# Five head tiles instead of six on the early rows of expert 0

## The chip, the cores and the metric

The kernel runs on one core of a Trainium2 chip. The metric is the device time of one launch in microseconds (us); three runs of the kernel before the change took 1330.22, 1332.2 and 1335.81 us, median 1332.2. The engines are named as in the profile: PE is TensorE (PEld its weight loads), DVE is VectorE, ACT is ScalarE, POOL is GpSimd, SP is SyncE; a q behind an engine's name is its instruction queue.

## What is computed

Input x is 32 x 256 tokens of width 256, 8192 tokens in all. First cross attention with 16 heads against a context of the same shape, added to x; then a mixture of 8 experts with low-rank additions, of which each token uses its two best.

```python
x = x + xattn(layernorm(x), ctx, ctx, wq, bq, wk, bk, wv, bv, wo, bo)   # 16 heads of 16
xf = layernorm(x)
scores = softmax(xf @ Wg.T);  weights, experts = top_k(scores, 2)       # 8 experts
h1 = xf @ (W1 + B1 A1).T + b1;  h3 = xf @ (W3 + B3 A3).T + b3           # width 512
y_e = (silu(h1) * h3) @ (W2 + B2 A2).T + b2
x = x + sum over the two experts of weight * y_e
```

The inputs are drawn from a fixed seed. The router's choices, worked out from the reference's formulas and inputs, send these numbers of rows to the experts 0 to 7: 1738, 2380, 1557, 1948, 2298, 2196, 2186, 2081 (16384 rows, two for each token). By blocks of 512 tokens, expert 0 gets 75, 60, 136, 54, 299, 94, 74, 88, 85, 110, 67, 100, 124, 60, 90 and 222 rows; the first thirteen blocks together give it 1366.

## The kernel before

The work has two stages. The attention stage goes through 16 blocks of 512 tokens (NB = 16). For each block the router picks two experts for each token, DVE works out a slot for each pick, and POOL scatters the normalized token with its gate weights into the DRAM buffer `rows`, where each expert has a region. Eight indirect DMAs scatter one block (`scatter(p, i)`, line 581, DMA at line 584).

The expert stage takes the rows of each expert in tiles of 256 rows (FT). A tile T of expert e runs on PE as `turn` (four transpositions of its rows, line 1550, done during the tile before), four `hidden` products m = 0 to 3 (line 80 to 82, three matmuls each time) and eight `output` products. ACT makes the silu (line 1653, `gated`), the high halves and the scaled output `y_out` (line 1688, `outer`); DVE makes the product of the gated branch (line 1735, `product`), the low halves (line 1741), the low half of the transposed rows (line 1720) and the sum `y_sum` (line 1799). POOL adds the 256 output rows to the output tensor by two indirect DMAs with accumulation (`send(T)`, DMA at line 1528). Each DMA is preceded by a tiny operation on POOL (line 1527 or 574) that holds it back.

The rows of a tile are known only when the router has finished the last block: a table made on DVE says where the tiles of each expert begin. So that PE need not wait for it, the first HEAD = 6 tiles are head tiles: they take the first 6 x 256 rows of expert 0 at fixed addresses, loaded after the first thirteen blocks have been scattered (`load_head`). If fewer rows are there by then, the rest of the head tiles is padding: `head_end` is the smaller of HEAD * 256 and the number of rows that expert 0 had after thirteen blocks, and the table later begins expert 0's further tiles at `head_end`. After the head tiles come the tiles of the table: for each expert but 0 six early tiles in straight code, in which the weights of the next expert are also merged (`update` on PE, `add` and `weights_low` on DVE, `weights_high` on ACT), and then a loop over its remaining tiles (`later_tiles`, line 1407). Before each expert every engine loads that expert's tile bounds from the table (`bounds`). For expert 0 there is only the loop; its head tiles merge the weights of expert 1.

The rest of the last block's work is interleaved with the head tiles through `chain(T, at)` on each engine, where at is the place in tile T: 0 to 3 behind the products m = 0 to 3, and 4 behind the low half of m = 3. On DVE the router's slots come at (2, 4) (`assign`), and the table in three parts: `count_tiles` (lines 1260 to 1269) at (3, 1), `begin_tiles` (1274 to 1281) at (3, 2), `place_tiles` (1286 to 1299) at (3, 4).

POOL's order around the change is written out by hand: `send(1)`; the last scatter of block 14; then, once the slots of block 15 are known, its scatters 0 to 2; `send(2)`; its scatters 3 to 7; `send(3)`; the further sends.

All POOL DMAs count up one semaphore for the output rows, `y_scattered`. At the end of tile T, `keep_token` on DVE (line 1760) waits until everything up to and including `send(T - 1)` has landed, since it overwrites the token numbers that those DMAs use; the two y_sum of the tile stand behind it in DVE's order, and on ACT y_out of tile T waits for them, with the silu of the next tile behind it.

SP waits for the table, then copies the tile rows into a register-readable row (line 1493), writes two blocks of padding behind the rows of experts 0 and 1 (line 1442), waits for these, for the copied table and for all scatters, loads the rows of tile HEAD (`load_rows`, line 1450), writes the padding of experts 2 to 7, and goes on with the tiles of the table.

Of the kernel before, what the change touches and what calls it, by code (L numbers as in the profile page):

```python
# [27 lines left out]
EXPERTS = 8  # L28
# [5 lines left out]
TT = TOK // P  # L34
# [6 lines left out]
EARLY = UNITS  # L41
# [5 lines left out]
NB = 16  # L47
# [21 lines left out]
LAST_SCATTERS = (16, 18, 20, 22, 24, 26, 28, 30)  # L69
WARM = dict(begin=20, keys=28, rows=20, slot=2, tail=4)  # L70
MERGES = {12: 0, 15: 1, 18: 2, 21: 3, 24: 4, 27: 5}
HEAD = EARLY
HALVED = ("turn", "max", "keys", "queries", "heads", "norm")


# [25 lines left out]
def program(nc, dram):  # L101

    with ExitStack() as ctx:
# [33 lines left out]
        for n in ("a", "r"):  # L137
# [117 lines left out]
                for p in HOMES for h in range(2)]  # L255
# [3 lines left out]
        vals_f = [vals[k][:].rearrange("p c h d -> p (c h d)") for k in range(RING)]  # L259
        xn_f = xn[:].rearrange("p a d -> p (a d)")  # L260
        head_rows = [t.rearrange("p (n d) -> p n d", d=D)[:, FA * h:FA * h + FA]
                     for t in (vals_f[0], vals_f[1], xn_f) for h in range(2)]
        last_use = [max(n for b, n in place.values() if b == k) + 1 for k in range(BANKS)]
        ex = experts(dram, sb, sem, dict(
            w=[w0, stack[2][:].rearrange("p s h t -> p (s h t)")[:, 0:2 * UNITS * 512].rearrange("p (h n) -> p h n", h=2)],
# [49 lines left out]
        def _(sp):  # L315
# [83 lines left out]
            def load_head():  # L399
# [6 lines left out]
                sp.wait_ge(pv_done, 4 * (2 * NB - 2))  # L406
                for T in range(HEAD):
                    sp.dma_start(head_rows[T], dram["rows"][FT * T:FT * T + FT, 0:D].rearrange("(n p) d -> p n d", p=P))\
# [96 lines left out]
        def _(pool):  # L505
# [76 lines left out]
            def scatter(p, i):  # L582
                k = p % 2
                pool.indirect_dma_start(  # L584
                    out=dram["rows"], out_offset=bass.IndirectOffsetOnAxis(ap=slot[k][:, i:i + 1], axis=0),
                    in_=row[k][:, i // 2, :], in_offset=None).then_inc(scattered[k], 16)
# [47 lines left out]
            pause(0, 7)  # L634
            scatter(NB - 2, 7)
            slots_known(NB - 1)
            for i in range(3):
                scatter(NB - 1, i)
            send(2)
            for i in range(3, 2 * TT):  # L640
                scatter(NB - 1, i)
            send(3)
            for T in range(4, HEAD):
                send(T)
# [392 lines left out]
        def _(dve):  # L1037
# [122 lines left out]
            def assign(fill):  # L1160

                p, out = fill[1], of(fill)
                dve.wait_ge(*ready(fill))
                done(dve.tensor_tensor(place_f[:], by_expert(out[:, 0:TT * EXPERTS]),
                                       taken[:, 0:EXPERTS].unsqueeze(1).to_broadcast([P, TT, EXPERTS]), ALU.add), p, 10)
                dve.tensor_tensor(taken[:, 0:EXPERTS], out[:, TT * EXPERTS:(TT + 1) * EXPERTS],
                                  taken[:, 0:EXPERTS], ALU.add).then_inc(free(fill)[0], 1)
                done(dve.tensor_tensor(picked[:], picks[:], place_f[:].unsqueeze(2).to_broadcast(
                    [P, TT, 2, EXPERTS]), ALU.mult), p, 11)
                done(dve.tensor_reduce(slot_f[:], picked[:], AX_X, ALU.add), p, 12)  # L1170
                done(dve.tensor_copy(slot[p % 2][:], slot_f[:].rearrange("p a n -> p (a n)")), p, 13)
                dve.sem_inc(slots_ready, 1)
# [132 lines left out]
            def chain(T, at):  # L1305

                if (T, at) == (0, 0):
                    divide(("sums", last, 3))
                if (T, at) == (0, 2):
                    low(("heads", last, 1))  # L1310
                if (T, at) == (0, 4):
                    output(("out", last, 1))
                if (T, at) == (1, 0):
                    dve.wait_ge(*free(("out", last, 1)))
                    moments("r", last, range(2, TT), False, True)
                    scales("r", last)
                if (T, at) == (1, 3):
                    low(("norm", last, 0))
                if (T, at) == (1, 4):
                    low(("norm", last, 1))  # L1320
                if (T, at) == (2, 0):
                    shift(("gate", last, 0))
                if (T, at) == (2, 1):
                    pick(last)
                if (T, at) == (2, 3):
                    weigh(last)
                if (T, at) == (2, 4):
                    assign(("rank", last, 0))
                if (T, at) == (3, 1):
                    count_tiles()  # L1330
                if (T, at) == (3, 2):
                    begin_tiles()
                if (T, at) == (3, 4):
                    place_tiles()

            for T in range(HEAD):
# [14 lines left out]
def experts(dram, sb, sem, at):  # L1351
# [55 lines left out]
    def later_tiles(engine, early_tile, tile):  # L1407

        engine.wait_ge(table_ready, 3)
        for e in range(EXPERTS):  # L1410
            first, last = bounds(engine, e)
            if e:
                for n in range(EARLY):
                    early_tile(first + n, e, n)
            with engine.Fori(first + EARLY, last) as T:
                tile(T, e)

# [19 lines left out]
    def sync_program(sp):  # L1437
# [43 lines left out]
        def early_rows(T, e, n):  # L1481
            if (e, n) == (1, 0):
                sp.wait_ge(padded, 16 * (EXPERTS - 2))
            load_rows(T + 1)
            if e + 2 < EXPERTS:
                if n == 0:
                    load_lora(e + 2)
                load_unit(e + 2, n)
# [420 lines left out]
```

## Time and profile before

| | |
|---|---|
| median of three runs | 1332.2 us |
| the profiled execution: time, span | 1331.41 us, 1329.6 us |
| PE busy | 1266.7 us, 95% of the span |
| DVE, ACT, POOL busy | 1052.3, 851.9, 533.1 us |
| chain that ended last, by engine | PE 84%, DVE 4%, issue 4%, DMA 3%, ACT 2% |
| output DMAs with accumulation (two for each tile) | 138 |

The profile is of one execution. Its span is 1329.6 us, and 1.81 us of the measured time of that execution lie around it. Times in the trace are counted from the start of the span. An entry in square brackets at the end of a row is how long the engine was idle before it and what released it.

### The profile page before, as it was taken

What the parts mean: (1) busy time and instruction counts of PE and PEld (TensorE: products, weight loads), DVE (VectorE), ACT (ScalarE), POOL (GpSimd) and SP (SyncE); (2) the same over time, 40 slices, a digit from 0 to 9 for tenths busy, and PEclk for the clock granted to TensorE, in tenths of its full rate; (3) what the DMA queues carried; (4) which work ended last, traced back from release to release, by engine and by line L of the source; (5) the groups of instructions that cost most, each with busy time, mean ns of one, the idle gap of its engine ahead of it and who ended that gap; (6) DMA issues with size and microseconds to landing.
All of it is one profiled execution on the core that took longest, in us unless ns stands there. A gap on an engine that the chain in (4) does not pass through costs nothing.

```text
span 1329.6 us, 35446 instructions
## 1 busy us (share of the span) xinstructions
PE 1266.7 (95%) x12040; PEld 990.2 (74%) x12086; DVE 1052.3 (79%) x3027; ACT 851.9 (64%) x1778; POOL 533.1 (40%) x714
## 2 busy tenths in 40 slices
PE   8899999999999999999988899999999999999997
PEld 6566666766666666667556678888888888888886
DVE  3679999999999999999776767767776767777665
ACT  5268777787777787777675555555565555555554
POOL 5212334344433444344215644433444443434444
PEclk9889999999999999999899999999999999999998
DMA  6668557566566575565465354444444444433343
GB/s 200 124 185 197 110 147 169 126 151 148 131 157 135 143 164 121 149 137 125 85 176 166 72 125 101 81 82 94 89 97 89 95 81 93 73 62 61 63 65 56
DMA packets 109138, 157.14 MB, mean 118 GB/s; under 512 B 17017, under 2 KB 90793, under 8 KB 104873
## 3 DMA queue, kind: packets, MB, share of 16 engines
q1 hardware_dynamic: 82818, 119.81, 37.7%
q0 software_dynamic: 26160, 35.28, 15.9%
q8 instruction: 91, 1.49, 0.5%
q14 instruction: 69, 0.57, 0.2%
HBM read 87.36 MB, written 67.04 MB: 116 GB/s over the span
## 4 chain that ended last, share of the span: by engine, by line
PE 84%; DVE 4%; issue 4%; DMA 3%; ACT 2%; POOL 1%; SPq 1%; POOLq 0%; ACTq 0%; DVEq 0%
PE pv_bank L818 9%; PE bank L81 9%; PE st_bank L802 8%; PE s_bank L787 8%; PE bank L82 8%; PE bank L80 7%; PE s_bank L80 4%; PE s_bank L81 4%; PE s_bank L82 4%; PE bank L708 2%; PE st_bank L1550 2%; PE pv_bank L80 2%; PE pv_bank L82 2%; PE pv_bank L81 2%; PE st_bank L81 2%
## 5 line engine op out<-in xcount | busy, mean ns | idle before, releaser
L1042 DVE TENSOR_REDUCE maxes<-s_bank 128x2 f32<-128x512 f32 x512 | 345.6, 684 | 64.3 <-PE s_bank L787 58.1
L898 ACT ACTIVATE expo<-st_bank 128x512 f32<-128x512 f32 x512 | 300.4, 597 | 65.5 <-PE st_bank L802 63.5
L1528 POOL DMA_INDIRECT out_y<-y_out,f_token x138 | 215.1, 1559 | 25.9 <-issue 14.0
L787 PE MATMUL s_bank<-stack 65*128 65x256 bf16 x1024 | 198.9, 275 | 7.1 <-DVE maxes L1042 5.1
L802 PE MATMUL st_bank<-stack 67*128 67x256 bf16 x1024 | 198.4, 275 | 3.6 <-ACT expo L898 3.4
L1527 POOL TENSOR_TENSOR f_hold<-ones 128x1 f32<-128x1 f32 x138 | 65.6, 475 | 305.6 <-ACT y_out L1688 305.6
L80 PE MATMUL s_bank<-xt_hi,stack 128*128 128x256 bf16 x600 | 163.7, 273 | 12.6 <-issue 7.2
L81 PE MATMUL s_bank<-xt_hi,stack 128*128 128x256 bf16 x600 | 163.5, 273 | 0.0
L82 PE MATMUL s_bank<-xt_lo,stack 128*128 128x256 bf16 x600 | 163.5, 273 | 0.0
L1688 ACT ACTIVATE y_out<-y_sum,gate 128x256 f32<-128x256 f32 x138 | 62.6, 500 | 157.2 <-DVE y_sum L1799 146.4
L1735 DVE SCALAR_TENSOR_TENSOR vals<-s_bank,b,vals 128x256 f32<-128x256 f32 x150 | 72.3, 483 | 113.8 <-ACT vals L1653 113.4
L818 PE MATMUL pv_bank<-expo,vals 128*32 128x256 f32 x2048 | 139.1, 390 | 1.1 <-ACT expo L898 1.1
L584 POOL DMA_INDIRECT expert_rows<-row,slot x128 | 129.4, 1011 | 21.4 <-issue 20.8
L80 PE MATMUL bank<-xt_hi,stack 128*128 128x256 bf16 x504 | 137.4, 273 | 0.0
L82 PE MATMUL bank<-xt_lo,stack 128*128 128x256 bf16 x504 | 137.3, 272 | 0.0
L81 PE MATMUL bank<-xt_hi,stack 128*128 128x256 bf16 x504 | 137.3, 272 | 0.0
L802 PEld LDWEIGHTS st_bank<-stack 67*128 67x128 bf16 x1024 | 92.8, 99 | 51.6 <-issue 17.2
L1741 DVE TENSOR_TENSOR ct_hi<-vals,ct_hi 128x256 bf16<-128x256 f32 x276 | 115.5, 419 | 12.0 <-ACT ct_hi L1658 2.7
L1658 ACT CAST ct_hi<-vals 128x256 bf16<-128x256 f32 x276 | 110.1, 400 | 22.3 <-DVE vals L1735 20.6
L787 PEld LDWEIGHTS s_bank<-stack 65*128 65x128 bf16 x1024 | 96.4, 98 | 32.8 <-DVE maxes L1042 19.0
L574 POOL TENSOR_TENSOR hold_pool<-ones 128x1 f32<-128x1 f32 x136 | 27.8, 209 | 220.9 <-PE st_bank L802 202.4
L1653 ACT ACTIVATE vals<-s_bank,b 128x256 f32<-128x256 f32 x150 | 69.6, 466 | 40.3 <-PE s_bank L82 40.1
(232 smaller groups left out, 3069.3 us busy)
## 6 DMA issues: line engine op xcount, KB each, us to landing
stack<-qk_scratch SPq DMA_DIRECT2D x256, 128.0 KB, 4.8
rows<-expert_rows SPq DMA_DIRECT2D x64, 260.0 KB
qk_scratch<-qk SPq DMA_DIRECT2D x32, 512.0 KB, 4.4
x<-in_x SPq DMA_DIRECT2D x16, 512.0 KB, 7.5
ctx_in<-in_ctx SPq DMA_DIRECT2D x16, 512.0 KB, 8.3
out_y<-x SPq DMA_DIRECT2D x32, 256.0 KB, 6.3
expo<-in_w_units SPq DMA_DIRECT2D x18, 256.0 KB, 3.5
x<-in_w_units SPq DMA_DIRECT2D x18, 256.0 KB, 3.1
```

Source lines behind the costliest of these rows:

```text
L80: pe.matmul(out, lhs_hi, rhs_hi, start=first, stop=False)
L81: pe.matmul(out, lhs_lo, rhs_hi, start=False, stop=False)
L82: return pe.matmul(out, lhs_hi, rhs_lo, start=False, stop=last)
L584: pool.indirect_dma_start(out=dram["rows"], out_offset=bass.IndirectOffsetOnAxis(ap=slot[k][:, i:i + 1], axis=0), in_=row[k][:, i // 2, :] ...
L787: ins = pe.matmul(s_bank[r % 2][:, n, :], stack[k][0:ROW_K, 0, h0 + n, a * P:(a + 1) * P], stack[k][0:ROW_K, 1, h0 + n, :], start=True, st ...
L802: ins = pe.matmul(st_bank[s % 2][:, n, :], stack[k][0:COL_K, 1, h, c * P:(c + 1) * P], stack[k][0:COL_K, 0, h, :], start=True, stop=True)
L818: ins = pe.matmul(pv_bank[32 * g:32 * g + 32, i % 2, :], vals[b % RING][:, c, 4 * i + g, :], expo[:, s, g % 2, :], start=c == 0, stop=c == ...
L898: act.activation(expo[:, s % E_RING], st_bank[s % 2][:], ACT.Exp, scale=SCALE).then_inc(exp_done, 1)
L1042: dve.tensor_reduce(maxes[:, t, h0:h0 + 2], s_bank[r % 2][:], AX_X, ALU.max).then_inc(max_done, 1)
L1528: pool.indirect_dma_start(out=dram["y"], out_offset=bass.IndirectOffsetOnAxis(ap=token[:, a:a + 1], axis=0), in_=y_out[:, a, :], in_offset ...
L1658: act.copy(act_hi[:, m, :], act_f[:, m, :]).then_inc(g_hi_ready, 1)
L1741: dve.tensor_tensor(act_lo[:, m, :], act_f[:, m, :], act_hi[:, m, :], ALU.subtract).then_inc(g_lo_ready, 1)
```

## The change

HEAD goes from 6 to 5. With it go one DMA of head rows, one padding block and one explicit `send`; `head_end` is cut at 1280 rows instead of 1536. The sixth tile of expert 0 is read from the table like all later ones, but it runs in straight code as an early tile, because it still merges the last part of expert 1's weights: `later_tiles` calls `early_tile(HEAD, 0, HEAD)` for expert 0 ahead of its loop. `early_rows` on SP loads no weights for it.

On DVE the three parts of the table are called earlier: `count_tiles` right behind `assign` at (2, 4), `begin_tiles` at (3, 0), `place_tiles` at (3, 1). On POOL all eight scatters of the last block come ahead of `send(2)`.

```diff
-HEAD = EARLY
+HEAD = EARLY - 1
@@ program
-                     for t in (vals_f[0], vals_f[1], xn_f) for h in range(2)]
+                     for t in (vals_f[0], vals_f[1], xn_f) for h in range(2)][0:HEAD]
@@ gpsimd
             slots_known(NB - 1)
-            for i in range(3):
+            for i in range(2 * TT):
                 scatter(NB - 1, i)
             send(2)
-            for i in range(3, 2 * TT):
-                scatter(NB - 1, i)
             send(3)
             for T in range(4, HEAD):
                 send(T)
@@ vector, chain
                 if (T, at) == (2, 4):
                     assign(("rank", last, 0))
+                    count_tiles()
+                if (T, at) == (3, 0):
+                    begin_tiles()
                 if (T, at) == (3, 1):
-                    count_tiles()
-                if (T, at) == (3, 2):
-                    begin_tiles()
-                if (T, at) == (3, 4):
                     place_tiles()
@@ later_tiles
-            if e:
-                for n in range(EARLY):
-                    early_tile(first + n, e, n)
+            for n in range(EARLY if e else 0):
+                early_tile(first + n, e, n)
+            if e == 0:
+                early_tile(HEAD, 0, HEAD)
             with engine.Fori(first + EARLY, last) as T:
                 tile(T, e)
@@ early_rows
-            if e + 2 < EXPERTS:
+            if e and e + 2 < EXPERTS:
```

## Rows read from the trace of the kernel before

**Rows 1.** The page's first line.

```profile
span 1329.6 us, 35446 instructions
```

**Rows 2.** Timeline, ACT: start us, duration us; one such cast per tile.

```profile
770.15 0.59 ACT L1643 CAST xt_hi<-st_bank 128x512 bf16<-128x512 f32 x1
...
778.71 0.59 ACT L1643 CAST xt_hi<-st_bank 128x512 bf16<-128x512 f32 x1
...
788.39 0.59 ACT L1643 CAST xt_hi<-st_bank 128x512 bf16<-128x512 f32 x1
...
796.69 0.59 ACT L1643 CAST xt_hi<-st_bank 128x512 bf16<-128x512 f32 x1
...
806.26 0.59 ACT L1643 CAST xt_hi<-st_bank 128x512 bf16<-128x512 f32 x1
```

**Rows 3.** The chain that ended last, 780 to 880 us: start us, us.

```profile
781.30 1.21 issue
```

**Rows 4.** Instructions on the output rows' token numbers: duration ns min/median/max; DMA landing.

```profile
L1528 POOL DMA_INDIRECT out_y<-y_out,f_token x138: 1549/1553/1807, 730.2 to 1324.1; - x138
...
DMA to landing us min/median/max: 3.5/3.8/5.3
```

**Rows 5.** Timeline, DVE, tile 3: start us, duration us.

```profile
753.52 0.88 DVE L1735 SCALAR_TENSOR_TENSOR vals<-s_bank,b,vals 128x256 f32<-128x256 f32 x2 [1.05 <-ACT vals L1653]
...
754.91 0.22 DVE L1260 TENSOR_TENSOR count<-taken,base 128x8 f32<-128x8 f32 x1
...
756.91 0.43 DVE L1741 TENSOR_TENSOR ct_hi<-vals,ct_hi 128x256 bf16<-128x256 f32 x1
...
757.64 0.22 DVE L1274 TENSOR_TENSOR earlier<-number 128x72 f32<-128x72 f32 x1
...
759.08 0.76 DVE L1741 TENSOR_TENSOR ct_hi<-vals,ct_hi 128x256 bf16<-128x256 f32 x2
...
761.08 0.16 DVE L1286 TENSOR_TENSOR begun<-tile_number,start_f 128x8 f32<-128x8 f32 x1
...
763.06 0.19 DVE L1299 CAST row_end<-taken 128x9 int32<-128x9 f32 x1
...
764.47 0.16 DVE L1760 COPY f_token<-token_next 128x2 uint32<-128x2 uint32 x1
```

**Rows 6.** Timeline, DVE, tile 4, which has no work of the last block.

```profile
766.34 0.88 DVE L1735 SCALAR_TENSOR_TENSOR vals<-s_bank,b,vals 128x256 f32<-128x256 f32 x2 [1.05 <-ACT vals L1653]
...
768.91 0.48 DVE L1735 SCALAR_TENSOR_TENSOR vals<-s_bank,b,vals 128x256 f32<-128x256 f32 x1 [0.77 <-ACT vals L1653]
...
770.24 0.48 DVE L1735 SCALAR_TENSOR_TENSOR vals<-s_bank,b,vals 128x256 f32<-128x256 f32 x1
...
773.03 0.16 DVE L1760 COPY f_token<-token_next 128x2 uint32<-128x2 uint32 x1
```

**Rows 7.** Timeline, POOL: the last block's first and third scatter, `send(2)`'s second DMA.

```profile
750.62 1.02 POOL L584 DMA_INDIRECT expert_rows<-row,slot  x1 [0.15 <-issue]
...
753.21 0.96 POOL L584 DMA_INDIRECT expert_rows<-row,slot  x1 [0.30 <-ACT y_out L1688]
...
756.58 1.57 POOL L1528 DMA_INDIRECT out_y<-y_out,f_token  x1 [0.16 <-issue]
```

**Rows 8.** Timeline, SP: the first table tile's rows.

```profile
769.95 0.41 SPq L1450 DMA_DIRECT2D rows<-expert_rows  x1
```

**Rows 9.** The padding DMAs of line 1442, each of the same 260 KB.

```profile
DMA to landing us min/median/max: 2.2/2.4/3.2
```

**Rows 10.** Timeline, PE: three first matmuls behind a pause.

```profile
732.56 1.09 PE L735 MATMUL bank<-ident,row 128*128 128x128 f32 x4 [2.47 <-ACT row L952]
...
754.06 0.28 PE L80 MATMUL s_bank<-xt_hi,stack 128*128 128x256 bf16 x1 [1.13 <-DVE vals L1735]
...
766.88 0.28 PE L80 MATMUL s_bank<-xt_hi,stack 128*128 128x256 bf16 x1 [1.99 <-DVE vals L1735]
```

**Rows 11.** One stretch: us, busy PE PEld DVE ACT POOL, granted clock, DMA share, GB/s.

```profile
730.00:735.00 5.00, 2.53 (x13) 2.22 (x13) 2.71 (x6) 4.43 (x11) 4.46 (x5) 0.72 0.65 150
```

## The prediction

> **What bounds the kernel now.** I read the page first: the span and, in it, that PE is the chain nearly everywhere [rows 1]. In the expert stage the time is therefore a number of tiles times the time of one. The second view is the cast of the transposed rows on ACT, one for each tile, a clock of the tiles; I call the cast for tile n cast n. Casts 5 to 9 stand at 770.15, 778.71, 788.39, 796.69 and 806.26 [rows 2]. An ordinary tile takes 8.30 us (cast 7 to 8). From cast 6 to 7 it takes 9.68, because at the crossing from the head tiles into the table's code the chain has 1.21 us in which nothing is waited for but the code itself [rows 3]. From cast 8 to 9 it takes 9.57: there the first early tile of expert 1 comes with its tile bounds and its share of merging. So tiles T = 8 onward are expert 1's, and expert 0 has eight tiles, 0 to 7; all experts together have 138 / 2 = 69 [rows 4]. The third view is DVE's timeline in tiles 3 and 4. Tile 3 is not bound by PE: DVE runs from product 0 at 753.52 through the table to the token copy at 764.47 with hardly a pause [rows 5]. PE is bound by DVE there, and in tile 4 it still pauses 1.99 us for product 0 [rows 10]. From cast 5 on PE leads again. So the change can act in two places: on the number of tiles, and on the time at which cast 5 happens.
>
> **The tiles.** This is the largest term and no duration. After thirteen blocks expert 0 has 1366 rows, as the reference's inputs give it. Six head tiles hold 1536, so the sixth holds 86 rows and 170 of padding. The table begins at row 1366: 1738 - 1366 = 372 rows, two tiles, and 6 + 2 = 8, which agrees with the casts. With five head tiles all 1280 rows are real, and 1738 - 1280 = 458 rows are left, still two tiles: 5 + 2 = 7. The change computes one tile fewer, 68 in all. The margins are wide: 458 lies between 256 and 512.
>
> Before, from cast 5 to cast 9 (expert 1's first early tile begun) it takes 806.26 - 770.15 = 36.11 us [rows 2]. After, there are three intervals in place of four. Cast 5 to 6 now has the crossing and an early tile with merging in straight code. Its nearest row is the like interval of expert 1, 9.57; the bounds are 8.56, a head tile without a crossing (cast 5 to 6), and 8.56 + (9.68 - 8.30) = 9.94, with the crossing as it is now. Then one loop tile, 8.30, and the same 9.57 into expert 1: 27.44. This saves 8.67 us (8.30 to 9.68 by the bounds). Going from straight code into the loop costs no more than an ordinary tile in the other experts, whose intervals repeat this pattern seven times. What the two removed DMAs (head rows, padding block) cost is nothing on the path: they are on SP far ahead of their users, and the scatters of block 13 that wait for the head rows on POOL end before the first head tile; bound 0 to 0.5 us of gain, taken as 0.
>
> **Moving the table on DVE.** The same instructions run, so nothing is removed. `count_tiles` is 756.91 - 754.91 = 2.00 us, `begin_tiles` 759.08 - 757.64 = 1.44, `place_tiles` 2.17 from its first start to the end of row_end at 763.25 [rows 5]. Count now stands ahead of the sums of tile 2, so y_out of tile 2 and product 0 of tile 3 come 2.00 later, at 755.52. Then come begin, product 1 with the merging sum (the two products and that sum are 754.91 - 753.52 = 1.39) and place: the table is complete at 755.52 + 1.39 + 1.44 + 2.17 = 760.52 in place of 763.25, 2.7 us earlier. Product 2 waits behind it, at 755.52 + 1.39 + 1.44 + 2.06 (place without the tail of its last cast) + 0.33 (the low half: 757.64 - 756.91, less 0.40 for a product) = 760.74. From product 2 to product 3 a tile without table work needs 770.24 - 768.91 = 1.33, and to the token copy 773.03 - 770.24 = 2.79 [rows 6]: the copy of tile 3 could run at 764.86, against 764.47. The order itself costs 0.4 us, because a little of DVE's table work no longer fills the wait between products 2 and 3.
>
> **Moving five scatters ahead of `send(2)` on POOL.** Behind `send(2)` waits more than the output: `keep_token` of tile 3 on DVE needs it landed, behind that stand both y_sum of tile 3, then on ACT y_out and the silu of tile 4, then product 0 of tile 4, and PE. The first and third scatter start at 750.62 and 753.21, so one takes 1.295 us; the eighth starts at 759.69. The second DMA of `send(2)` starts 756.58 - 753.21 = 3.37 after the last scatter ahead of it [rows 7], so at 763.06. Such a DMA lands 3.8 us after its start (3.5 to 5.3, 138 of them) [rows 4]: 766.86. Before, it landed at about 760.4, four us before it was wanted. The token copy of tile 3 therefore runs at 766.9, not 764.86: 2.4 us later than before (2.1 to 3.9 by the bounds). The distance from this copy to product 0 of tile 4 (1.87) and on to cast 5 (3.81) is a chain without slack [rows 2, 5, 6], so cast 5 comes 2.4 later, at 772.6. I take 3.8 since two further padding writes beside it are a light load.
>
> On the trace such a DMA takes at least 3.5 us [rows 4]. The Trainium skill, "DMA: Bandwidth & Descriptors", section "Anatomy of one DMA — SWDGE (gpsimd) path", fits about 2.0 us plus the bytes at 436 GB/s, for these 131 KB an estimate of 2.3 us. By that the copy would wait only until 765.4 and the change would be 1.5 us better than I forecast. [...]
>
> **The rows of tile 5 on SP.** They are needed when PE transposes them, before cast 5. Before, SP issued the first table load 769.95 - 763.25 = 6.70 after the table, with the copy of the table and two padding writes in between [rows 5, 8]. With the table at 760.52 the load goes out at 767.22. A padding DMA of the same size lands in 2.2 to 3.2 us [rows 9], so the rows are there by 769.4 to 770.4, over two us before cast 5 at 772.6. Were the send not late, cast 5 would stand at 770.6 and the rows would be just in time. The last scatter now ends 4 us earlier, so `all_scattered` is not what ends the wait. The load of tile 6's rows stands behind six padding writes on SP as before, and has a whole tile until it is used.
>
> **The sum.** 1329.6 - 8.67 + 2.4 = 1323.3 us of span, with the 1.81 around it 1325.1. The profiled execution took 1331.41, 0.8 under the median of the runs, so against that median: 1332.2 - 6.3 = 1325.9 us.
>
> **Rivals.** (a) The send is not late for DVE: its landing is hidden, or the wait ends some other way; then only the 0.4 of the order stays, the gain is 8.3 and the time 1323.9. For it speaks that nothing in the old trace shows this wait binding; against it the start at 763.06 and the smallest landing of 3.5.
>
> (b) The clock falls. TensorE's granted clock is 0.72 in the mean of 730 to 735, so 2.8 of 5 us at 1.2 GHz, around a pause of 2.47 us [rows 10, 11]; after 1.99 us at 766.88 it did not fall. In tile 3 PE paused 1.13 for product 0 until 754.06 [rows 10]; with product 0 2.00 later the pause is 3.1 us. A fall of about 3 us would end while DVE is still the bound and cost nothing. If it lasts until tile 3's outputs and tile 4's first hidden products, some 5 us of work at half speed come 1.5 to 2.5 us later: 1327.9. The Trainium skill, "TensorE: Matmul & The Clock Gate", section "HAM oscillation — how this bites in real kernels", warns of work that again and again waits for data: each pause can be paid once more as slow matmuls. By it this rival would be the likely one; the trace so far has it only in one stretch of this junction.
>
> (c) The tile is not saved: the change doesn't do this part. It decides at 1482 early rows: with 1482 or more, the old kernel has 6 + 1 tiles too. There are 1366, and the cadence shows eight. If it were so, casts 5 to 9 would be 9.57 + 8.30 + 8.30 + 9.57 = 35.74, 0.4 less than now, and with 2.4 for the send the kernel would be 2.0 slower: 1334.2. (d) More than 6.7 us slower needs several stalls at once, such as the table's rows landing a whole tile late; I have no row for it.
>
> **How the numbers follow.** The forecast 0.50, (a) 0.20, (b) 0.18, (c) 0.06, others 0.06. What a measurement of this kernel can tell from no change is about 0.5%, 6.7 us, a time of 1325.5; the forecast lies 0.4 us on the near side of it. So a third or more of its chance is beyond: 0.5 x 0.4 + 0.20 = 0.40 faster, 0.54 the same, 0.06 slower. The range holds the forecast with its bounds, (a) and (b): 1323.0 to 1329.0.
>
> **What would show it right or wrong.** In the profile after: 136 output DMAs; three casts' intervals, 9.6, 8.3 and 9.6, from cast 5 to expert 1's first early tile; the table complete 2.7 us earlier; the token copy of tile 3 waiting for the output DMA, about 2 us; cast 5 near 772.6; the rows of tile 5 landed before it. 138 output DMAs would undo the sum; a token copy at 764.9 means (a); a granted clock well under 1 between 756 and 768 means (b).

## The result, and the profile after

The changed kernel took 1326.76 us (median of 12 runs, 1323.6 to 1333.44). The kernel before, measured beside it, took 1330.99 (12 runs). The ratio is 0.9968, with a 95% interval of 0.9954 to 0.9982: a gain of 4.3 us, between 2 and 6, which is less than the 0.5% that was called measurable ahead. The forecast was 1325.9 us, 6.3 under a median of 1332.2, with a range of 1323.0 to 1329.0. The profiled execution took 1328.91 us.

First the page: fewer instructions than before [rows 1], a span 2.5 us shorter.

```profile
span 1327.1 us, 35250 instructions
```

The number of output DMAs, from the view of the instructions on the output rows' token numbers: 136 where there were 138 [rows 4], so 68 tiles.

```profile
L1526 POOL DMA_INDIRECT out_y<-y_out,f_token x136: 1553/1557/1802, 732.2 to 1321.4; - x136
```

Then the clock of the tiles, ACT's timeline (start us, duration us), casts 3 to 8. Lines below 600 are as before, those of the experts' code are two lower.

```profile
747.46 0.58 ACT L1641 CAST xt_hi<-st_bank 128x512 bf16<-128x512 f32 x1
...
765.51 0.59 ACT L1641 CAST xt_hi<-st_bank 128x512 bf16<-128x512 f32 x1 [0.30 <-remote]
...
775.55 0.59 ACT L1641 CAST xt_hi<-st_bank 128x512 bf16<-128x512 f32 x1
...
785.36 0.59 ACT L1641 CAST xt_hi<-st_bank 128x512 bf16<-128x512 f32 x1
...
793.66 0.59 ACT L1641 CAST xt_hi<-st_bank 128x512 bf16<-128x512 f32 x1
...
803.31 0.59 ACT L1641 CAST xt_hi<-st_bank 128x512 bf16<-128x512 f32 x1
```

Cast 8 is now the first early tile of expert 1. From cast 5 it is 803.31 - 775.55 = 27.76 us away, where before it was 36.11 [rows 2]: 8.35 saved. But from cast 3 to cast 5 it takes 775.55 - 747.46 = 28.09, where the trace of before has casts 3, 4 and 5 at 746.97, 758.44 and 770.15, 23.18: 4.91 given back. The rest of the difference of the two spans is elsewhere: cast 0 comes 1.99 later (712.96 for 710.97), casts 0 to 3 take 1.50 less (34.50 for 36.00), and from expert 1 to the end it is 0.45 more. 1.99 - 1.50 + 4.91 - 8.35 + 0.45 = -2.50. The first two terms are no work of the change, as the second run of the same kernel shows (below). The change itself is worth 8.35 - 4.91 = 3.4 us in this profile.

Where the 4.91 went is read on three engines. DVE's timeline: the end of the table, product 2, product 3, the token copy, all of tile 3.

```profile
760.62 0.16 DVE L1297 CAST row_end<-taken 128x9 int32<-128x9 f32 x1
...
761.08 0.47 DVE L1733 SCALAR_TENSOR_TENSOR vals<-s_bank,b,vals 128x256 f32<-128x256 f32 x1
...
765.24 0.48 DVE L1733 SCALAR_TENSOR_TENSOR vals<-s_bank,b,vals 128x256 f32<-128x256 f32 x1 [2.79 <-ACT vals L1651]
...
768.39 0.16 DVE L1758 COPY f_token<-token_next 128x2 uint32<-128x2 uint32 x1
```

The table and product 2 are where the forecast put them. The token copy, forecast to wait for the DMA of `send(2)`, doesn't wait. Instead product 3 comes 4.16 us behind product 2, not 1.33, and it waits for the silu on ACT. ACT's timeline:

```profile
764.73 0.47 ACT L1651 ACTIVATE vals<-s_bank,b 128x256 f32<-128x256 f32 x1 [2.74 <-remote]
765.51 0.59 ACT L1641 CAST xt_hi<-st_bank 128x512 bf16<-128x512 f32 x1 [0.30 <-remote]
```

That silu waits for the fourth hidden product of tile 3, hidden(3,3), and the cast for the transposition of tile 4's rows. PE's timeline has the last matmul of both:

```profile
760.64 0.27 PE L82 MATMUL s_bank<-xt_lo,stack 128*128 128x256 bf16 x1
760.75 0.60 PE L1548 MATMUL st_bank<-ident,xn 128*128 128x128 f32 x4
```

They are recorded as over at 760.91 and 761.35. The silu starts 3.8 us behind the one, the cast 4.2 us behind the other, with ACT idle. "remote" is how the profile labels a releaser that it can't name; the kernel before has no such wait in this stretch. I call this a late signal. Each of the other 271 silus behind a hidden product in this trace starts within 0.2 us of the product's recorded end, or follows on ACT's other work without a pause. Meanwhile POOL works through the scatters and `send(2)`, one DMA behind the other:

```profile
756.53 0.96 POOL L584 DMA_INDIRECT expert_rows<-row,slot  x1 [0.30 <-issue]
757.80 0.96 POOL L584 DMA_INDIRECT expert_rows<-row,slot  x1 [0.31 <-issue]
759.07 0.96 POOL L584 DMA_INDIRECT expert_rows<-row,slot  x1 [0.30 <-issue]
760.34 0.96 POOL L584 DMA_INDIRECT expert_rows<-row,slot  x1 [0.30 <-issue]
761.69 1.69 POOL L1526 DMA_INDIRECT out_y<-y_out,f_token  x1 [0.16 <-issue]
763.78 1.57 POOL L1526 DMA_INDIRECT out_y<-y_out,f_token  x1 [0.16 <-issue]
```

The silu is released 0.95 us after the last of these ten has begun. The granted clock, by the windows view (us, length, busy PE PEld DVE ACT POOL, clock, DMA share, GB/s), did fall behind the pause in tile 3, as rival (b) had it:

```profile
758.00:760.00 2.00, 2.00 (x12) 1.38 (x10) 1.79 (x9) 0.77 (x2) 1.70 (x2) 0.50 0.38 133
760.00:762.00 2.00, 1.85 (x15) 1.28 (x14) 1.78 (x9) 0.41 (x1) 1.51 (x4) 0.94 0.26 96
762.00:764.00 2.00, 1.93 (x15) 1.24 (x15) 0.42 (x1) 0.00 (x0) 1.84 (x3) 1.00 0.22 61
764.00:766.00 2.00, 0.00 (x0) 0.00 (x0) 0.48 (x1) 0.97 (x3) 1.34 (x1) 1.00 1.05 239
766.00:768.00 2.00, 0.79 (x4) 0.58 (x5) 1.77 (x7) 0.91 (x3) 0.00 (x0) 0.77 0.81 135
768.00:770.00 2.00, 2.00 (x12) 1.40 (x10) 1.21 (x4) 0.91 (x2) 0.18 (x1) 0.50 0.44 104
770.00:772.00 2.00, 2.00 (x18) 1.72 (x17) 0.48 (x1) 0.47 (x1) 1.70 (x2) 0.88 0.89 300
```

0.50 is 1.2 GHz. The clock falls twice: once behind PE's pause of 3.02 us for product 0 (until 756.45), and again behind its pause of 3.21 us for the low half of product 3 (until 767.21). So there are four candidates for the 4.91: the landing of `send(2)`, the falls of the clock, the late signal, and the new order on DVE. The late signal may come from the order on POOL or on DVE.

### The profile page after: what moved, and what is told of

It reads as the page before. It is cut to its first block, busy times and chain, and to the rows that moved or that the text cites. A ratio compares the mean times of both kernels' runs of the same rounds, so it can differ in the third digit from the quotient of the medians.

```text
span 1327.1 us, 35250 instructions
## 1 busy us (share of the span) xinstructions
PE 1266.5 (95%) x12010; PEld 983.1 (74%) x12010; DVE 1048.7 (79%) x3011; ACT 849.1 (64%) x1767; POOL 529.2 (40%) x710
## 4 chain that ended last, share of the span: by engine, by line
PE 85%; issue 4%; DMA 3%; DVE 3%; ACT 3%; POOL 1%; SPq 0%; another core or an unknown queue 0%; ACTq 0%; POOLq 0%; DVEq 0%
PE pv_bank L816 10%; PE st_bank L800 9%; PE bank L80 8%; PE bank L82 8%; PE bank L81 8%; PE s_bank L785 8%; PE s_bank L80 4%; PE s_bank L82 4%; PE s_bank L81 4%; PE bank L706 3%; PE st_bank L1548 2%; PE pv_bank L80 2%; PE pv_bank L82 2%; PE pv_bank L81 2%; PE st_bank L81 2%
## 5 line engine op out<-in xcount | busy, mean ns | idle before, releaser
L80 PE MATMUL s_bank<-xt_hi,stack 128*128 128x256 bf16 x584 | 160.6, 275 | 12.9 <-issue 10.5
L81 PE MATMUL s_bank<-xt_hi,stack 128*128 128x256 bf16 x584 | 160.4, 275 | 0.0
L82 PE MATMUL s_bank<-xt_lo,stack 128*128 128x256 bf16 x584 | 160.3, 275 | 0.0
```

Source lines behind the costliest of these rows:

```text
L80: pe.matmul(out, lhs_hi, rhs_hi, start=first, stop=False)
L81: pe.matmul(out, lhs_lo, rhs_hi, start=False, stop=False)
L82: return pe.matmul(out, lhs_hi, rhs_lo, start=False, stop=last)
```

## The experiments

### The change again

> The changed kernel once more, for the spread and a second profile. In the first profile cast 5 came 62.6 us after cast 0 (before 59.2), the clock stood at 1.2 GHz from 756.8 to 760.3 and again near 768, and ACT stood still for 2.7 us ahead of the silu (3, 3). Theory S (the output DMA of send(2) comes late): the token copy of tile 3 is never earlier than about 3.8 us after the second DMA of send(2) starts, clock or no clock. Theory C (the clock): wherever PE pauses 3 us in tile 3, the granted clock falls behind it, and the time of a run goes with it. If the 2.7 us of ACT belong to the change they are here again; if they were chance, not. Time 1324 to 1330.

Ratio to the kernel before 0.9961 (0.9942 to 0.9980), medians 1327.53 and 1332.6. Casts 3 to 5 took 28.11 us, casts 5 to 8 27.60: the two terms repeat. The span was 1323.2, 3.9 less than in the first profile, and of that 3.54 was there already at cast 0 (709.42 for 712.96), before the expert stage. Casts 0 to 3 come in about 34.5 or 36.1 us in all kernels, old and new. Neither is the change. hidden(3,3) ended at 756.19 here and the silu began at 761.15, 4.96 late; its idle time was 2.70. And the granted clock stayed at full speed between 753 and 761 though PE paused as long. So the first fall of the clock cost nothing in the first profile: 28.09 with it, 28.11 without. The second fall is here again, behind a pause of 3.17 us, and so both numbers contain it. The windows view of this run:

```profile
765.00:767.00 2.00, 2.00 (x11) 1.45 (x10) 0.62 (x2) 1.20 (x3) 0.48 (x2) 0.50 0.65 196
```

### Matmuls in PE's pause

```diff
+                if (T, at) == (3, 1):
+                    pe.wait_ge(*free(("gate", last, 0)))
+                    for _ in range(18):
+                        pe.matmul(of(("gate", last, 0))[:, 0:P], ident[:], ones[:], start=True, stop=True)
```

> The changed kernel with 18 idle matmuls of 128 columns (about 2.2 us) on PE behind the second hidden product of tile 3, into a bank that the last block has done with; nothing else changes. Theory C: the clock stays at 2.4 GHz in tile 3, the outputs of tile 3 come earlier, and the time falls by 1 to 2 us. Theory S: the token copy of tile 3 is held by the DMA anyway, so the time does not change by more than 0.5 us, though the clock stays up.

Ratio 0.9992 (0.9971 to 1.0012), median 1329.93, 2.4 over the change on the same chip; casts 3 to 5 took 29.88, 1.8 more. The pause was filled, the clock stayed at full speed until 763, and nothing was won. The late signals came here too, and earlier: a sum on DVE and the silu of hidden(3,2) waited for them. DVE's timeline:

```profile
761.40 0.69 DVE L1769 TENSOR_TENSOR x<-st_bank,x 128x512 f32<-128x512 f32 x1 [4.44 <-remote]
```

ACT's timeline:

```profile
764.37 0.47 ACT L1655 ACTIVATE vals<-s_bank,b 128x256 f32<-128x256 f32 x1 [8.76 <-remote]
```

The last matmul of hidden(3,2) is recorded as over 6.8 us before its silu. So neither the clock nor the pause is what makes a signal late. What the second fall costs this run doesn't tell: behind the stall for these signals the clock stood at 0.50 from 763 to 770.

### `send(2)` behind three scatters again

```diff
-            for i in range(2 * TT):
+            for i in range(3):
                 scatter(NB - 1, i)
             send(2)
+            for i in range(3, 2 * TT):
+                scatter(NB - 1, i)
```

> The changed kernel with POOL's old order: scatters 0 to 2, send(2), scatters 3 to 7. Theory S: the token copy of tile 3 no longer waits, cast 5 comes about 2 us earlier and the time is about 2 us under the changed kernel, 1324 to 1325; the rows of the first table tile may become late by up to 1 us, since the last scatter ends at about 764.5. Theory C: the pause of PE in tile 3 is still 3 us, the clock still falls, and the time is that of the changed kernel within 1 us.

This is five head tiles and DVE's new order with POOL's old one. Ratio 0.9954 (0.9937 to 0.9971), median 1325.4 beside 1327.53 for the change on the same chip. ACT had no wait for silu or cast: cast 3 to 4 took 14.80 in place of 17.98. The token copy stood 17.67 behind cast 3; in the kernel before it was 764.47 - 746.97 = 17.50 [rows 5]. So DVE's order costs 0.2. But casts 3 to 5 still took 25.09, 1.9 more than before. The first sum of tile 3's output, which comes after the copy, found a late signal in its turn, 2.5 us behind its matmul, and the second stands behind it. DVE's timeline:

```profile
765.10 0.42 DVE L1799 TENSOR_TENSOR y_sum<-pv_bank,ctx_in 128x256 f32<-128x256 f32 x1 [1.65 <-remote]
```

Its 1.65 us of waiting and the 0.2 of the copy are the 1.9.

### Both orders, six head tiles

```diff
-HEAD = EARLY - 1
+HEAD = EARLY
```

> The kernel before with both new orders (table early on DVE, all scatters ahead of send(2) on POOL) and HEAD still 6. All theories: the tile is the 8.7 us, so this is slower than the changed kernel by 8 to 9 us, 1333.5 to 1336, and slower than the kernel before by what the junction costs: 2.4 us by theory S alone, 3.5 to 5 us with the clock's falls of theory C. 138 output DMAs.

With it go the other lines of the diff that serve the smaller HEAD. Ratio 1.0041 (1.0023 to 1.0059), which is 5.5 us; median 1336.04, 8.5 over the change on the same chip. There are 138 output DMAs again; casts 3 to 5 took 28.18, casts 5 to 9 36.07, and 36.07 - 27.60 = 8.5. So the two parts add up: the tile is worth 8.5, the orders cost 28.18 - 23.18 = 5.0. The late signal is in it, 3.8 us. And the token copy did wait for `send(2)` here, by very little, until 4.87 us after its second DMA had started (761.33). DVE's timeline:

```profile
766.20 0.17 DVE L1757 COPY f_token<-token_next 128x2 uint32<-128x2 uint32 x1 [0.24 <-DMA out_y<-y_out,f_token]
```

### The old order on DVE alone

```diff
                     assign(("rank", last, 0))
+                if (T, at) == (3, 1):
                     count_tiles()
-                if (T, at) == (3, 0):
+                if (T, at) == (3, 2):
                     begin_tiles()
-                if (T, at) == (3, 1):
+                if (T, at) == (3, 4):
                     place_tiles()
```

> The changed kernel with DVE's old order of the table (count at (3, 1), begin at (3, 2), place at (3, 4)); POOL's new order stays, so ten of its DMAs go back to back. In the runs so far with that order ACT started the silu (3, 3) about 2.7 us later than PE's and DVE's records call for, 3.8 to 5 us after the recorded end of hidden (3, 3). Theory P (PE's signals are seen late during POOL's burst): the late start stays somewhere between 756 and 765, at a place where ACT or DVE waits for PE. Theory D (it comes from the new order on DVE or the 3 us pause of PE): it is gone. On the sum: the table is complete 2.7 us later, the rows of tile 5 land at about 773 and cast 5 with them, so the time is that of the changed kernel plus 0 to 1 us, 1327 to 1329.

Five head tiles and POOL's new order, with the table on DVE in its old places. Ratio 1.0010 (0.9993 to 1.0027), median 1333.59 (1330.76 for the kernel before on that chip). I had expected at most 1 us more than the change; by the ratios it is about 5. ACT's timeline:

```profile
765.07 0.47 ACT L1652 ACTIVATE vals<-s_bank,b 128x256 f32<-128x256 f32 x1 [5.24 <-remote]
...
780.78 0.58 ACT L1642 CAST xt_hi<-st_bank 128x512 bf16<-128x512 f32 x1 [3.65 <-PE st_bank L1549]
```

hidden(3,3) was over at 758.34, so the silu is 6.7 late. The late signal at hidden(3,3) doesn't need DVE's new order; with POOL's new order alone it is there. (A late signal at another place came with POOL's old order as well, in the run with `send(2)` behind three scatters.) Behind it `place_tiles` waits too, the table is complete only at 770.16, and cast 5 waits for the rows of tile 5, whose load went out at 776.72. Casts 3 to 5: 32.33.

### The smaller HEAD alone

> HEAD = 5 alone: both old orders. The tile is saved (136 output DMAs). The junction is that of the kernel before until tile 4, then the rows of tile 5 come from the table: loaded at 770, landed by 772.7, so PE waits about 3 us for them ahead of cast 5. By the rows: cast 3 to 5 about 23.2 + 3.3 = 26.5 us, less than the 28.1 of the changed kernel, and the time 1 to 2 us below it, 1325 to 1326. Theory S (the sum of the prediction, without any late signal) has it 1 us above the changed kernel instead.

Both orders as before, five head tiles. Ratio 0.9979 (0.9963 to 0.9994), median 1328.7; casts 3 to 5 took 26.67. No wait for a late signal shows. What is late is the rows of tile 5: their load went out at 771.41, and cast 5 waits for their transposition (ACT's timeline).

```profile
775.28 0.58 ACT L1644 CAST xt_hi<-st_bank 128x512 bf16<-128x512 f32 x1 [3.44 <-PE st_bank L1551]
```

With the table where it was, the saved tile costs 26.67 - 23.18 = 3.5 us at cast 5. With DVE's move added, and nothing else (the run with `send(2)` behind three scatters), this wait is gone. The junction came as expected (26.5); a time 1 to 2 us below the change did not: the ratio, 0.9979, is not below those of the change, 0.9961 to 0.9976.

### `send(2)` later, behind tile 4's first hidden product

```diff
             for i in range(2 * TT):
                 scatter(NB - 1, i)
+            hidden_done(4, 0)
             send(2)
```

> The changed kernel with send(2) held on POOL until PE has done the first hidden product of tile 4. Now eight DMAs go back to back, not ten, and send(2) is late by design. Theory P in the form that the two sends are needed: the silu (3, 3) starts on time, 0.5 us behind product (3, 2)'s high half, near 3.7 us earlier. In the form that the eight scatters are enough: it starts late as before. Theory S in both: the token copy of tile 3 comes 3.8 us or more after the second DMA of send(2) starts and waits for it. Time above the changed kernel by 1 to 4 us.

Ratio 1.0018 (1.0000 to 1.0036), by the ratios 6 to 8 us more than the change, where I had expected 1 to 4; casts 3 to 5 took 34.30. This leaves the eight scatters in an unbroken row, without the two DMAs of `send(2)` behind them. The silu of hidden(3,3) was 1.9 us late, its idle time 0.86, and casts 3 to 4 took 15.70. The price of a late landing shows by itself, in DVE's timeline:

```profile
776.91 0.17 DVE L1759 COPY f_token<-token_next 128x2 uint32<-128x2 uint32 x1 [8.04 <-DMA out_y<-y_out,f_token]
```

The second DMA had started at 772.19, so the copy ran 4.7 us after it, where I had counted 3.8.

### `send(2)` ahead of all eight scatters

```diff
+            send(2)
             for i in range(2 * TT):
                 scatter(NB - 1, i)
-            send(2)
```

> The changed kernel with send(2) ahead of all eight scatters of the last block. Burst and sends are apart and the burst begins 7 us later, at about 758. Theory P: the silu (3, 3) is on time, and a late signal shows instead in tile 4, since the scatters end at about 768; the rows of tile 5 wait for the last scatter and land 3 to 4 us later than in the changed kernel. Time about that of the changed kernel, 1326 to 1329.

Ratio 1.0010 (0.9985 to 1.0036), where I had expected about the time of the change; casts 3 to 5 took 31.21. hidden(3,3) was on time (casts 3 to 4: 14.78), as now the row of DMAs begins later, at 760.2, and lasts to 774. The late signals moved with it: DVE's sum of tile 3 and ACT's silus of tile 4. DVE's timeline:

```profile
773.37 0.42 DVE L1797 TENSOR_TENSOR y_sum<-pv_bank,ctx_in 128x256 f32<-128x256 f32 x1 [3.83 <-remote]
```

ACT's timeline:

```profile
777.06 0.47 ACT L1651 ACTIVATE vals<-s_bank,b 128x256 f32<-128x256 f32 x1 [1.98 <-remote]
```

### A gap in the row of scatters

```diff
             for i in range(2 * TT):
+                if i == 5:
+                    for k in range(2 * TT):
+                        pause(1, k)
                 scatter(NB - 1, i)
```

> The changed kernel with eight 128x1 subtractions on POOL between the fifth and the sixth of the eight scatters of the last block: the same DMAs in the same order, but in bursts of five and of three plus the two of send(2), about 2 us apart; send(2) 2 us later. If the late signals come from the length of the run of indirect DMAs: the activation of hidden(3,3) starts within 0.3 us of the end of its last matmul, cast 3 to cast 4 is near 15.5 us instead of 18.05, and the token copy of tile 3 waits 1 to 2 us for send(2), so cast 3 to cast 5 stays at 27 to 28.5 us. If any indirect DMA under way at that time is enough, or the cause lies elsewhere in the new order: the activation is 3 to 6 us late again, cast 3 to cast 4 is 18 us or more, and cast 3 to cast 5 28 to 30 us.

This tests the row of DMAs by itself. The kernel ran once (1330.78 us), so only its profile is read. It is as the first theory says: the silu of hidden(3,3), whose matmul was over at 760.97, found its signal there when ACT came to it at 762.00, and casts 3 to 4 took 14.82 us. ACT's timeline:

```profile
762.00 0.47 ACT L1654 ACTIVATE vals<-s_bank,b 128x256 f32<-128x256 f32 x1
```

DVE's timeline:

```profile
769.26 0.17 DVE L1761 COPY f_token<-token_next 128x2 uint32<-128x2 uint32 x1 [3.93 <-DMA out_y<-y_out,f_token]
```

The copy waited 3.93 for `send(2)`, twice what I expected; its second DMA began at 764.86, 4.4 us before. Casts 3 to 5 took 30.04, 2 us more than with the late signal. The copy stands at 21.71 behind cast 3, 0.8 later than in the changed kernel, since the gap also holds back `send(2)`. The rest lies behind the copy and is the clock: from there to cast 5 it is 8.33, and the 24 hidden matmuls of tile 4 took 5.31 us (771.67 to 776.98) where the kernel before needs 2.79 for them. The windows view of this run:

```profile
772.00:774.00 2.00, 2.00 (x12) 1.38 (x11) 0.94 (x3) 0.06 (x1) 1.84 (x3) 0.50 1.04 245
```

So in the changed kernel two limits lie on top of each other: taking one away uncovers the other.

### `send(2)` behind six scatters

```diff
-            for i in range(2 * TT):
+            for i in range(6):
                 scatter(NB - 1, i)
             send(2)
+            for i in range(6, 2 * TT):
+                scatter(NB - 1, i)
```

> The changed kernel with send(2) after six scatters and the last two behind it. If the late signals need eight or more indirect DMAs back to back by the time of hidden(3,3): its activation (DMAs six and seven under way) is on time, send(2) is no longer late for the token copy of tile 3 (second DMA near 761.2 with cast 0 as in the changed kernel), cast 3 to cast 5 is 24.5 to 26 us and the time that of send_order, ratio 0.995. If the late signals come with the long burst whatever its order: some signal of 758 to 766 is 2 to 5 us late and cast 3 to cast 5 is 27 to 29 us, ratio 0.9965 to 0.998.

Between the two theories: the silu was 1.85 us late with six scatters and the first DMA of `send(2)` in a row before it, its idle time 0.89. Casts 3 to 5 took 26.18. Ratio 0.9970 (0.9953 to 0.9987), median 1327.29. Cast 5 waited here for the rows of tile 5, loaded at 768.14, 4.4 us before it. ACT's timeline:

```profile
761.67 0.47 ACT L1653 ACTIVATE vals<-s_bank,b 128x256 f32<-128x256 f32 x1 [0.89 <-remote]
...
772.51 0.59 ACT L1643 CAST xt_hi<-st_bank 128x512 bf16<-128x512 f32 x1 [1.86 <-PE st_bank L1550]
```

### The better version and the change, once more on one chip

> The same kernel as send_order (five head tiles and the new order of the table on DVE, but send(2) after three scatters, as before the change), beside the changed kernel and send_mid on one chip. If the late signals cost what the traces show, this one is faster than the changed kernel by 2 to 3 us, ratio to the kernel before 0.9945 to 0.9965, cast 3 to cast 5 near 25 us. If send_order was a lucky run, the two agree within 1 us.

> The changed kernel once more, for the comparison with send_order2 and send_mid on one chip: ratio to the kernel before 0.9955 to 0.998, cast 3 to cast 5 near 28.1 us, the activation of hidden(3,3) 2.7 us idle behind its matmul.

`send(2)` behind three scatters: 1326.16, ratio 0.9960 (0.9945 to 0.9975). The change: 1328.63, ratio 0.9976 (0.9960 to 0.9991). Casts 3 to 5 took 25.20 and 28.20, as in the first runs of both; the silu of the change was 4.7 us late, idle for 3.61. Between the two the medians differ by 2.5 us here and by 2.1 on the other chip. From the single times of both chips the difference of the means is 1.8 us, give or take 1.5. So this version beats both kernels, by a little.

## Why the forecast was right, and where not

**The tiles: right.** The table has two tiles of expert 0, and all experts together have 68. 27.44 us were forecast from cast 5 to expert 1; 27.76, 27.60 and 27.97 were measured. The crossing in straight code took 785.36 - 775.55 = 9.81 us, within its bounds (8.56 to 9.94) and near the upper one; in the other two profiles of the change it was 9.65 and 10.02. The way into expert 1 took 9.65. The saving is 8.35, not 8.67. The padding DMAs and the head rows that went cost or gave nothing that can be seen.

**DVE's order: right.** 0.4 was forecast, 0.2 measured (the run with three scatters). The table was complete at 760.78 in the first profile (the end of row_end), 13.32 behind cast 3; forecast 13.55. That this matters shows in the smaller HEAD alone: cast 5 waits 3.44 us for rows there.

**POOL's order: the sign right, the size and the reason wrong.** The forecast put `send(2)`'s second DMA 16.09 behind cast 3, and it was 16.32 (763.78). It put the copy at 19.9, waiting for the landing, and the copy came at 20.9 without a wait. The step that failed is "the token copy of tile 3 therefore runs at 766.9": the landing was not the last thing. Product 3 waited for a signal of PE that reached ACT 3.8 us late. And the landing itself was mis-sized. From the start of the second DMA to the copy it is 4.4 to 4.9 us where tile 3's copy waits (4.40 with the gap, 4.72 with `send(2)` later, 4.87 with both orders and six head tiles), not 3.8. With 4.4, `send(2)` alone would have put the copy at 763.78 + 4.4 = 768.2, 0.2 ahead of where it was. So the right price of `send(2)` was some 3 us, and the late signal stood just above it. The forecast had a mechanism that is there, but as the second of two, and the sign came right for a reason that it didn't name.

**From the copy to cast 5: wrong.** I called these 5.68 us a chain without slack, to be carried over. After, they are 775.55 - 768.39 = 7.16, and 7.24 and 6.85 in the other runs of the change. Before, the first two silus of tile 4 stood ready when ACT had done y_out, recorded as one pair (x2). After, they come one by one, each waiting for PE. PE ran its matmuls of tile 4 late, since its own chain had paused for the low half behind product 3:

```profile
767.21 0.40 PE L80 MATMUL pv_bank<-stack,ct_hi 128*128 128x256 bf16 x1 [3.21 <-DVE ct_hi L1739]
...
768.46 0.42 PE L80 MATMUL s_bank<-xt_hi,stack 128*128 128x256 bf16 x1
...
771.96 0.27 PE L82 MATMUL s_bank<-xt_lo,stack 128*128 128x256 bf16 x1
```

And it ran them slowly, at the clock's second fall. From 767.21 to 772.23 they are the last two output products of tile 3 and the first two hidden products of tile 4, 30 matmuls in 5.02 us. The kernel before took 3.45 for the same 30, from 761.22 to 764.67, at full speed and ahead of the copy:

```profile
761.22 0.28 PE L80 MATMUL pv_bank<-stack,ct_hi 128*128 128x256 bf16 x1
...
764.40 0.27 PE L82 MATMUL s_bank<-xt_lo,stack 128*128 128x256 bf16 x1
```

That is 1.57 us more, and the way from the copy to cast 5 is 1.48 longer. In the other two profiles of the change the 30 matmuls took 5.12 and 4.72, so 1.67 and 1.27 more, and the way is 1.56 and 1.17 longer. Each time the two agree to about 0.1. (With both orders and six head tiles it is 1.67 and 1.24; PE starts these matmuls 0.3 us further ahead of the copy there.) Where the clock didn't fall behind the copy, in both runs with `send(2)` behind three scatters, the way is 7.42 and 7.50, of which 1.65 and 1.72 are the wait for the late signal; what is left, 5.8, is close to the old 5.68. So a stall this long costs PE its lead, and the fall of the clock behind it is paid in full. No run takes the second fall away and leaves the late signal, so this rests on the agreement of these rows.

The 4.91 is 3.43 to the copy and 1.48 behind it, against 2.4 and 0 in the sum: 2.5 us of the gain. With the 0.3 of the tiles this is the whole difference between 6.3 forecast and 3.4 in the profile. The median, with 4.3, lies between the two, and its interval holds the 3.4 and only just fails the 6.3. That the time itself came within 0.9 us of the forecast is in part luck: the forecast was counted from a median of 1332.2, and the kernel before has 1330.99 by twelve runs.

**The rows of tile 5: right for this kernel, not in general.** The load went out at 767.89, forecast 767.7 by the shift of cast 3. But from the load to a cast 5 that waits for it it is 3.9 us (the smaller HEAD alone) to 4.4 (six scatters), not the 2.2 to 3.2 taken from the padding DMAs [rows 9] with nothing behind them. In rival (a) I had the rows just in time; they would have been 0.5 to 1 us late (767.22 + 3.9 to 4.4, against 770.6). The better version has them at 25.1 behind cast 3 without a wait, so there is little left to win behind it.

**Rivals.** (a) names the copy that doesn't wait, and that is what the trace shows, but it isn't the case: the time was not gained. (b) is there in two places. The fall that it expected, behind the pause for product 0, came in two of the three profiles of the changed kernel, and cost nothing, as its own condition said: DVE was the bound. A second fall, behind the pause that the late signal makes, came in all three; it met tile 4's first hidden products, which (b) names as the costly case, and cost 1.2 to 1.6 us. The Trainium skill, "TensorE: Matmul & The Clock Gate", section "HAM oscillation — how this bites in real kernels", would have made (b) the costly one. The first fall doesn't agree: the first two profiles, with and without it, are 0.02 us apart. The second one does: a wait for data is paid once more as slow matmuls. In the gap run, too, the fall at 772 to 776 came where ACT waited for PE. (c) fell with the 136 DMAs.

**What stays open** is why the signals are late. What the runs show: all the waits for late ones fall in the stretch in which POOL works through this row of indirect DMAs, with five to eight of them begun when the matmul ends; they move with the row; consumers on ACT and on DVE are hit; with eight scatters alone the silu is 1.9 us late instead of 3.8 to 5.0, with a gap behind the fifth at most 1.0 (one execution); the clock and PE's pause make no difference. What they don't show is a length from which it begins: the kernel before and the smaller HEAD alone issue ten in a row too, three scatters, `send(2)`, five scatters. There no wait shows, but the signals have 1 to 2.8 us to spare, which would hide a small lateness. The ends of matmuls are modelled in the trace, so it can't be said from it whether PE's work was truly over and its signal was held back, or whether the records stand too early. The starts speak for the first: in the first profile PE has started 18 further matmuls behind the late ones by 763.72, those at 761.94 and 762.51 within 0.1 us of the low halves that they wait for, and the silu starts at 764.73. Either way the consumer comes late, and the time is real: casts 3 to 4 18.0 us with it, 14.8 without.

## What to carry over

A saved tile is worth what its interval says, wherever the following tiles are bound by the same engine; count the rows and read the cadence, and that term holds. A move on a queue that nobody seems to wait for is priced by what is behind it, and not only by its landing: ask as well what else a long unbroken row of DMAs does to its neighbours, and look for the order that breaks it where the path is tight (three scatters ahead of `send(2)` won about 2 us, a gap in the row did not). When a stall is put into a chain, work that used to run ahead on another engine is lost too; a distance read behind the stall is not carried over. And look at the granted clock behind every pause that the change makes, also behind those that the forecast doesn't have.

## What the runs showed of the hardware

- Signals of PE reached ACT and DVE 1.9 to 7.7 us after the recorded end of the matmul, in the middle or later part of a row of seven to ten indirect DMAs on POOL. In the first profile of the change no other silu waited more than 0.2 us past its product's recorded end.
- An accumulating indirect DMA of 131 KB held back the copy that waits for it for 4.4 to 4.9 us from its start in tile 3, and for 5.2 and 5.5 in tile 4 of the two runs with `send(2)` behind three scatters; the landings in the kernel before had a median of 3.8 and went up to 5.3. The Trainium skill, "DMA: Bandwidth & Descriptors", section "Anatomy of one DMA — SWDGE (gpsimd) path", gives an estimate of 2.3 us for it; the runs don't agree, and they don't show why.
- The granted clock fell to 0.50 behind a pause of 3.0 us of PE in two profiles of the changed kernel and not in the third with the same pause. Behind the next pause, of 3.2 to 3.7 us, it fell in all three, and 30 matmuls took 4.7 to 5.1 us in place of 3.45.
